# Projections of the local layers: one float32 product in place of three split float32r products

### What does this kernel compute?

```python
def _layer(x, wqkv, qs, ksc, wo, lg, lb, w1, b1, w2, b2):   # local layer, used twice
    h = shift_token(x)                       # second half of the channels from the token before
    q, k, v = jnp.split(h @ wqkv, 3, axis=-1)          # 128 -> 3 x 512
    q, k = l2norm(q) * qs, l2norm(k) * ksc             # 8 heads of 64
    q, k = rotary_xpos(q, k)
    o = local_attention(q, k, v)                       # windows of 64, one window back
    x = x + o @ wo
    h = shift_token(x)
    h = layernorm(h) * lg + lb
    a, g = jnp.split(h @ w1 + b1, 2, axis=-1)          # 128 -> 2 x 341
    return x + (a * gelu(g)) @ w2 + b2
```

### What does the change do?

The three matmuls on split parts become one float32 matmul from the unsplit operands. ScalarE copies the transposed activations to float32, VectorE no longer makes a remainder, and the split of the weights is gone; the weights of both layers lie in tiles of their own (`wqkv_l`, `w1_l`) and are loaded in the first part, that of the feed-forward still scaled by the norm's gain on ScalarE. The shifted load of item 1 moves ahead of the wait for the end of the first part and of the loads of small weights. The order of TensorE's work stays.

```diff
         def load_local():
-            sp.dma_start(wqkv_in[:, :], wqkv[0]).then_inc(kept["attn_in"], 16)
+            for l in range(LAYERS):
+                sp.dma_start(wqkv_l[:, l, :], wqkv[l]).then_inc(kept["attn_in"], 16)
...
-        def load_attention():
-            wait_apart(sp, attn_split, 1, passed_sp)
-            sp.dma_start(wqkv_in[:, :], wqkv[1]).then_inc(attn_in, 16)
...
+        wait_apart(sp, xT_ready, 1, passed_sp)
+        shift_tokens(sp, x_slot, seq_tiles(work, 1), x_loaded)
         wait_apart(sp, y_taken, STEPS, passed_sp)
         load_small()
-        load_attention()
...
-        def project_qk(n, t, i, users):
+        def project_qk(n, l, t, i, users):
             wait_freed(pe, users)
             if t == 0:
-                pe.wait_ge(hT_low, n + 1)
+                pe.wait_ge(hT_ready, n + 1)
                 if is_first(n):
                     pe.wait_ge(y_taken, STEPS)
-            multiply_parts(bank[:, QK_AT[i][t], :], lambda a: hT[:, a, t * P:(t + 1) * P],
-                           lambda b: wqkv_parts[:, b, i * INNER:(i + 1) * INNER]).then_inc(qk_ready[i], 1)
+                    pe.wait_ge(attn_in, 16 * LAYERS)
+            nc.tensor.matmul(bank[:, QK_AT[i][t], :], hT[:, t * P:(t + 1) * P], wqkv_l[:, l, i * INNER:(i + 1) * INNER],
+                             start=True, stop=True).then_inc(qk_ready[i], 1)
...
-            multiply_parts(bank[0:CHUNK, GATE_AT[c], :], lambda a: w1_parts[:, a, 1, c * CHUNK:(c + 1) * CHUNK],
-                           lambda b: h2T_parts[:, b, :]).then_inc(g_ready, 1)
+            nc.tensor.matmul(bank[0:CHUNK, GATE_AT[c], :], w1_l[:, l, 1, c * CHUNK:(c + 1) * CHUNK], h2T[:, :],
+                             start=True, stop=True).then_inc(g_ready, 1)
...
-        def split_attention():
-            act.wait_ge(attn_in, 32)
-            act.wait_ge(v_ready, 4 * NB)
-            for i in range(2):
-                act.wait_ge(qk_ready[i], 4 * NB)
-            for i in range(3):
-                nc.scalar.activation(wqkv_parts[:, 0, i * INNER:(i + 1) * INNER], wqkv_in[:, i * INNER:(i + 1) * INNER], ACT.Copy)\
-                    .then_inc(attn_high, 1)
...
-            nc.scalar.activation(hT[:, 0, :], bank[:, X_AT, :], ACT.Copy).then_inc(hT_high, 1)
+            nc.scalar.activation(hT[:, :], bank[:, X_AT, :], ACT.Copy).then_inc(hT_ready, 1)
...
-        def split_x(n):
-            if isinstance(n, int) and n == NB:
-                split_attention()
-            dve.wait_ge(hT_high, n + 1)
-            nc.vector.tensor_tensor(hT[:, 1, :], bank[:, X_AT, :], hT[:, 0, :].bitcast(F32), ALU.subtract).then_inc(hT_low, 1)
...
-        def take_low(n):
-            if isinstance(n, int) and n == NB:
-                split_feed()
-            dve.wait_ge(h3_high, n + 1)
-            nc.vector.tensor_tensor(h2T_parts[:, 1, :], bank[:, H3_AT, :], h2T_parts[:, 0, :].bitcast(F32), ALU.subtract).then_inc(h3_split, 1)
```

More of the change, by code:

```diff
@@ L138, in global_attention @@
     x_base = kept["late"][:, 2 * SEQ:3 * SEQ]
-    wqkv_in, wqkv_parts, w1_in, w1_parts = kept["wqkv_in"], kept["wqkv_parts"], kept["w1_in"], kept["w1_parts"]
+    wqkv_l, w1_in, w1_l = kept["wqkv_l"], kept["w1_in"], kept["w1_l"]
     table, mask_b, ident_b, x_slot_l = kept["table"], kept["mask_b"], kept["ident_b"], kept["x_slot"]
@@ L231, in _ @@
         load_local()
-        wait_apart(sp, kept["feed_split"], 1, passed_sp)
+        wait_apart(sp, kept["feed_high"], 1, passed_sp)
         wait_apart(sp, fold_done, 1, passed_sp)
@@ L495, in add_folded, with copy_mask @@
                                     ALU.add).then_inc(fold_done, 1)
[L497 to L511, removed]
+        def copy_mask():
+            dve.wait_ge(mask_in, 16)
+            nc.vector.tensor_copy(mask_b[:, :], mask0[:, :])
+            nc.vector.tensor_copy(ident_b[:, :], ident[:, :])
         def step(i, s, past, more):
             n = ROUND * i + s
-            if 4 <= past <= 8:
-                split_local(past)
+            if past == 8:
+                copy_mask()
             row_max(n, 0)
@@ L600, in exponent, with scale_local @@
             last.then_inc(exp_done, 1)
[L602 to L611, removed]
+        def scale_local():
+            act.wait_ge(kept["feed_in"], 32)
+            act.wait_ge(bias_in, 16 * 8 * LAYERS)
+            nc.scalar.activation(w1_l[:, 0, :, :], w1_in[:, :, :], ACT.Identity, scale=ln_l[:, 0, 0:1]).then_inc(kept["feed_high"], 1)
         def step(i, s, past, more):
             n = ROUND * i + s
-            if 3 <= past <= 6:
-                split_local(past)
+            if past == 6:
+                scale_local()
             if past:
@@ L841, in local_layers @@
     b1_l, ln_l = kept["b1_l"], kept["ln_l"]
-    attn_in, attn_high, attn_split, feed_in, feed_high, feed_split, x_loaded = (
-        kept[k] for k in ("attn_in", "attn_high", "attn_split", "feed_in", "feed_high", "feed_split", "x_loaded"))
+    attn_in, feed_in, feed_high, x_loaded = (kept[k] for k in ("attn_in", "feed_in", "feed_high", "x_loaded"))
     y_taken, ln_done, base_stored = kept["y_taken"], kept["ln_done"], kept["base_stored"]
@@ L852, in local_layers @@
     b2_l = sb("b2_l", [P, P])
-    hT = sb("hT", [P, 2, SEQ], F32R)
+    hT = sb("hT", [P, SEQ])
     squares = sb("squares", [P, 2, 2 * INNER])
@@ L873, in local_layers @@
     out_slot = sb("out_slot", [P, TILES, P])
-    h2T_parts = sb("h2T_parts", [P, 2, SEQ], F32R)
+    h2T = sb("h2T", [P, SEQ])
     gelu = sb("gelu", [CHUNK, 2, SEQ])
@@ L884, in local_layers @@
     xT_ready = sem("xT_ready")
-    hT_high, hT_low = sem("hT_high"), sem("hT_low")
+    hT_ready = sem("hT_ready")
     qk_ready = [sem("q_ready"), sem("k_ready")]
@@ L902, in local_layers @@
     h2_done, h3_ready = sem("h2_done"), sem("h3_ready")
-    h3_high, h3_split = sem("h3_high"), sem("h3_split")
+    h3_taken = sem("h3_taken")
     a_ready, g_ready = sem("a_ready"), sem("g_ready")
@@ L925, in load_x @@
         def load_x(n):
-            if is_first(n):
+            if isinstance(n, int) and n <= 1:
                 return
@@ L996, in _ @@
     def _(pe):
[L997 to L1000, removed]
         @if_there
@@ L1010, in project_qk, with project_v @@
         @if_there
-        def project_qk(n, t, i, users):
+        def project_qk(n, l, t, i, users):
             wait_freed(pe, users)
             if t == 0:
-                pe.wait_ge(hT_low, n + 1)
+                pe.wait_ge(hT_ready, n + 1)
                 if is_first(n):
                     pe.wait_ge(y_taken, STEPS)
-            multiply_parts(bank[:, QK_AT[i][t], :], lambda a: hT[:, a, t * P:(t + 1) * P],
-                           lambda b: wqkv_parts[:, b, i * INNER:(i + 1) * INNER]).then_inc(qk_ready[i], 1)
+                    pe.wait_ge(attn_in, 16 * LAYERS)
+            nc.tensor.matmul(bank[:, QK_AT[i][t], :], hT[:, t * P:(t + 1) * P], wqkv_l[:, l, i * INNER:(i + 1) * INNER],
+                             start=True, stop=True).then_inc(qk_ready[i], 1)
         @if_there
-        def project_v(n, t, users):
+        def project_v(n, l, t, users):
             wait_freed(pe, users)
             if t == 0:
-                pe.wait_ge(hT_low, n + 1)
+                pe.wait_ge(hT_ready, n + 1)
                 if is_first(n):
                     pe.wait_ge(y_taken, STEPS)
-            multiply_parts(bank[:, V_AT[t], :], lambda a: hT[:, a, t * P:(t + 1) * P],
-                           lambda b: wqkv_parts[:, b, 2 * INNER:3 * INNER]).then_inc(v_ready, 1)
+                    pe.wait_ge(attn_in, 16 * LAYERS)
+            nc.tensor.matmul(bank[:, V_AT[t], :], hT[:, t * P:(t + 1) * P], wqkv_l[:, l, 2 * INNER:3 * INNER],
+                             start=True, stop=True).then_inc(v_ready, 1)
         @if_there
@@ L1116, in up_gate, with up_value @@
         @if_there
-        def up_gate(n, c, users):
+        def up_gate(n, l, c, users):
             wait_freed(pe, users)
             if c == 0:
-                pe.wait_ge(h3_split, n + 1)
-            multiply_parts(bank[0:CHUNK, GATE_AT[c], :], lambda a: w1_parts[:, a, 1, c * CHUNK:(c + 1) * CHUNK],
-                           lambda b: h2T_parts[:, b, :]).then_inc(g_ready, 1)
+                pe.wait_ge(h3_taken, n + 1)
+                if isinstance(n, int) and n in (0, NB):
+                    pe.wait_ge(feed_high, 1 + n // NB)
+            nc.tensor.matmul(bank[0:CHUNK, GATE_AT[c], :], w1_l[:, l, 1, c * CHUNK:(c + 1) * CHUNK], h2T[:, :],
+                             start=True, stop=True).then_inc(g_ready, 1)
         @if_there
-        def up_value(n, c, users):
+        def up_value(n, l, c, users):
             wait_freed(pe, users)
             if c == 0:
-                pe.wait_ge(h3_split, n + 1)
-            multiply_parts(bank[0:CHUNK, VALUE_AT[c], :], lambda a: w1_parts[:, a, 0, c * CHUNK:(c + 1) * CHUNK],
-                           lambda b: h2T_parts[:, b, :]).then_inc(a_ready, 1)
+                pe.wait_ge(h3_taken, n + 1)
```

(75 more changed lines are left out.)

### What does the profiler show before the change?

The page is one execution under the profiler, slowest core; times in us unless marked ns, Lnnn a source line. Parts: engine busy times, 40 slices in busy tenths (PEclk is TensorE's granted clock), DMA queues, the critical chain, the costliest instruction groups (busy, mean ns, idle before and its releaser), DMA issues.

```text
span 3255.0 us, 76103 instructions
## 1 busy us (share of the span) xinstructions
PE 3106.8 (95%) x25752; PEld 2160.3 (66%) x25752; DVE 2340.1 (72%) x4232; ACT 2283.3 (70%) x6196; POOL 1785.7 (55%) x2282
## 2 busy tenths in 40 slices
PE   7999999999999999999999968999999999999996
PEld 4666666666656656656666646777777777777775
DVE  5777767777767767767777756777777877777773
ACT  5666666666666666666666636777777778888884
POOL 2444344344444434434434457777777777777773
PEclk9999999999999999999999989999999999999998
DMA  5000000000000000000000011111111111222211
GB/s 119 6 11 4 8 12 10 2 12 11 1 12 11 5 9 11 11 3 11 8 1 8 11 46 37 37 36 35 35 35 36 37 44 47 49 49 48 48 47 40
DMA packets 95339, 81.54 MB, mean 25 GB/s; under 512 B 47539, under 2 KB 84413, under 8 KB 92989
## 3 DMA queue, kind: packets, MB, share of 16 engines
q1 hardware_dynamic: 95036, 77.80, 9.7%
HBM read 19.08 MB, written 8.39 MB: 8 GB/s over the span
## 4 chain that ended last, share of the span: by engine, by line
PE 75%; DVE 13%; DMA 4%; issue 4%; ACT 1%; SPq 1%; POOL 1%; DVEq 0%; ACTq 0%; POOLq 0%
PE bank L322 15%; PE bank L340 15%; PE bank L313 13%; PE bank L999 10%; PE bank L262 8%; DMA late<-x_mid 4%; PE bank L350 4%; PE bank L1091 2%; DVE rot_sin L1405 2%; DVE rot L1401 2%; PE bank L1035 2%; PE bank L1043 2%; DVE sumsq L1415 2%; DVE negmax L1432 1%; PE bank L1065 1%
## 5 line engine op out<-in xcount | busy, mean ns | idle before, releaser
L658 POOL TENSOR_SCALAR probs<-probs,rec 128x512 f32<-128x512 f32 x1024 | 696.3, 693 | 973.7 <-DVE rec L449 953.9
L598 ACT ACTIVATE probs<-bank,negmax 128x512 f32<-128x512 f32 x1024 | 692.3, 684 | 321.2 <-DVE negmax L444 300.7
L444 DVE TENSOR_REDUCE negmax<-bank 128x2 f32<-128x1024 f32 x512 | 623.0, 1217 | 370.4 <-PE bank L313 370.4
L322 PEld LDWEIGHTS bank<-ident,probs 128*128 128x128 f32 x4096 | 452.8, 141 | 227.0 <-issue 169.0
L322 PE MATMUL bank<-ident,probs 128*128 128x128 f32 x4096 | 573.9, 278 | 12.5 <-issue 9.9
L340 PE MATMUL bank<-probsT,v 128*64 128x512 f32 x2048 | 498.1, 607 | 0.9 <-DVE late L474 0.9
L313 PE MATMUL bank<-kT,qT 64*128 64x512 f32 x3072 | 465.1, 420 | 1.6 <-DVE kT L439 1.4
L592 ACT ACTIVATE probsT<-bank 128x512 f32<-128x512 f32 x512 | 305.8, 597 | 225.9 <-PE bank L322 225.9
L313 PEld LDWEIGHTS bank<-kT,qT 64*128 64x128 f32 x3072 | 268.3, 186 | 229.1 <-issue 124.8
L1560 POOL TENSOR_TENSOR rot<-rot,rot_sin 128x1024 f32<-128x1024 f32 x128 | 303.9, 2374 | 167.5 <-DVE rot_sin L1405 164.1
L453 DVE COPY probsT<-bank 128x512 f32<-128x512 f32 x512 | 351.2, 686 | 39.2 <-PE bank L322 24.7
(11 more groups left out here) (120 smaller groups left out, 5221.4 us busy)
## 6 DMA issues: line engine op xcount, KB each, us to landing
v_mix<-v SPq DMA_DIRECT2D x32, 512.0 KB, 4.6
v_mix<-v SPq DMA_DIRECT2D x32, 384.0 KB, 6.0
x_slot<-in_L_attn_x SPq DMA_DIRECT2D x16, 256.0 KB, 2.9
work<-in_L_attn_x SPq DMA_DIRECT2D x8, 512.0 KB, 7.3
work<-late SPq DMA_DIRECT2D x16, 256.0 KB, 2.4
resid<-late SPq DMA_DIRECT2D x16, 256.0 KB, 2.1
x_slot<-work SPq DMA_DIRECT2D x32, 128.0 KB
late<-x_mid SPq DMA_DIRECT2D x32, 128.0 KB
```

What stands on the lines that cost most here:

```text
L322: last = nc.tensor.transpose(bank[:, 4 + h, k * P:(k + 1) * P], probs[:, t, h, k * P:(k + 1) * P], ident[:, :])
L444: nc.vector.tensor_reduce(negmax[:, t, :], bank[:, 2 * (t % 2):2 * (t % 2) + 2, :], AX_X, ALU.max, negate=True).then_inc(max_ready, 1)
L598: last = nc.scalar.activation(probs[:, t, h, :], bank[:, 2 * (t % 2) + h, :], ACT.Exp, bias=negmax[:, t, h:h + 1], accum_out=sums[:, t, h: ...
L658: nc.gpsimd.tensor_scalar(probs[:, t, h, :], probs[:, t, h, :], rec[:, t, h:h + 1], 1.0, ALU.mult, ALU.mult).then_inc(normed, 1)
```

### What were the times without the change?

| what | value |
|---|---|
| median of 3 executions (lowest to highest) | 3254.63 us (3250.75 to 3256.49) |
| the profiled execution, its own time | 3256.86 us |
| its span in the trace | 3255.0 us |
| busy over the span: PE, DVE, ACT, POOL | 3106.8, 2340.1, 2283.3, 1785.7 us |
| PE busy and granted clock, 1900 to 2400 us | 461.20 of 500 us, 0.96 |
| PE busy and granted clock, 2400 to 3100 us | 681.54 of 700 us, 1.00 |
| DVE and ACT busy, 2400 to 3100 us | 543.62 and 565.25 of 700 us |

### Did it help?

New time over old: 1.0118, so slower.

| | before | after |
|---|---|---|
| median, us | 3255.56 (3250.75 to 3257.73, 4 runs) | 3292.17 (3289.22 to 3293.83, 4 runs) |
| ratio | | 1.0118, interval 1.0106 to 1.0130 |
| span of the profiled execution, us | 3255.0 | 3289.6 |

The kernel became 1.2% slower. The page of the kernel after: busy time, share and instructions of each engine, then two of the costliest groups (columns as in the earlier trace rows).

The account below looks back on a forecast made before the run. The prediction took TensorE to bound the local part. Its terms, 3254.6 + 80 - 22 - 12, gave about 3300 us, 8 times in 10 between 3276 and 3324 us.

Parts of the forecast that it names:

- That TensorE bounds the local part and its time goes almost whole into the time: Local part, 2400 to 3100 us: TensorE busy 681.54 of 700 us; VectorE work that disappears is mostly off the path.
- The new product costs 0.14 us more, +80 us in all: Local layers' products: 0.87 us each against 0.73 us; 18 products in each of 32 items make 576, about +80 us.
- 22 us saved by the waits that go: TensorE's waits for item 1's shifted load (12.4 us) and hT's remainder (4.5 and 9.2 us): 22 of 26 us saved.
- Another 10 us from lighter queues and covered waits: Lighter VectorE and ScalarE queues, and waits inside a step that longer products now cover, give perhaps 10 us.
- 2 us from the first part: Splits dropped from the first part save perhaps 2 us.
- The way to the other side: A projection takes two 243 ns records, 0.49 us: 140 us saved, near 3080 us; faster by over 0.2% got chance 0.07.

### Why was the prediction right, and which of its sizes were off?

The main cause of the slowdown is the form of the product on TensorE, which bounds the second part of the program, the local layers. A float32 product of 512 columns takes 0.857 us of it, three float32r matmuls 0.73 us, and there are 576 such products. With three float32r matmuls put back and the rest of the change kept, the kernel took 3235.54 us instead of 3292.17. One step, from an item (one sequence in one of the two layers, 32 in all) to the next, took 39.83 us instead of 41.73 near the end of the local part (a late step) and 40.09 instead of 41.79 near its start (an early one). That test left the remainders out, so it computed something else, but TensorE did the same number of matmuls as in the kernel before: 39.28 us of busy time in a step, 39.35 before.

Point by point:

- *That TensorE bounds the local part and its time goes almost whole into the time* held. Of 0.124 us x 18 = 2.2 us a step, 1.9 us arrived in the late steps and 1.7 us in the early ones. The rest took the place of idle time that TensorE had inside a step (in a late step 0.53 us with three float32r matmuls, 0.22 us with the float32 product).
- *The new product costs 0.14 us more, +80 us in all*, from 0.87 us estimated for it. The direction was right, and so was the way to it, from float32 matmuls of 128 columns (226 ns a product) as a bound; the size was a little high. Measured are 0.857 us, 0.124 us more, 71 us. Of these, 55 us reached the time: 53.4 us from the first item's transposes to the last item's, and 1.9 us behind them.
- *22 us saved by the waits that go*: about 16 us were. The failing term is the load of item 1, whose wait was 12.4 us. The waits for the remainder of hT, the transposed activations, were 13.7 us in all, so at least 8.3 of the 22 us were counted for the load. Moved early in the kernel before and with nothing else changed, it shortened the way from item 0 to item 3 by 6.6 us, because TensorE then waited 6.3 us for GpSimd's work on item 0. In the changed kernel, taking the early load away cost 3.9 us of that stretch. The other part, the waits for the remainder of hT, was sized about right: leaving the splits of the second layer's weights out of the kernel before saved 7.5 us in one step and 0.9 us in another.
- *Another 10 us from lighter queues and covered waits* was too low. The lighter VectorE gave 0.05 us a step early and 0.2 us late, about 3 us in all. The covered waits are 71 - 55 = 16 us.
- *2 us from the first part*: not shown either way. The first part ended (first transpose of x) at 1884.16 us before and 1882.45 us after, but at 1879.64 us in a kernel that has the first part of before, so its spread between executions is larger than the term.
- *The way to the other side*, that a projection takes two float32 records of 512 columns at 243 ns each, was ruled out, and the reading of those records as two side by side was right. Records that use half of the array's columns start two at a time, 430 ns from one pair to the next; those that use all columns start singly, 429 ns apart.

From item 0 to item 31 the traces differ by 1279.83 - 1245.41 = 34.4 us. The kernel with three float32r matmuls stands between them: the product adds 53.4 us to it, and the rest of the change takes 19.0 us from the kernel before. Of these 19.0 us, 7.2 are in the way from item 0 to item 3 (the load alone gave 6.6), 8.6 in the two steps at the change of layers where the splits stood, and 3.1 in all other steps. They are parts of one difference and so must add up; that the causes are these rests on the runs in which the load or the splits alone were changed.

The terms of the prediction came to +46 us, and the two spans differ by 34.6 us. Of the 11 us between, 9 are the product term. The savings, 34 us forecast and 37 measured, came out near each other partly by luck: what the load gives was counted too high and the covered waits too low.

The Trainium skill, FP8 and Floating Point Precision, section TensorE Precision Notes, says that true float32 makes four passes through the array, of the high and low parts of both operands. The trace agrees roughly in time: 0.857 us for a product whose float32r matmul takes 0.24 us, so 3.5 times as long as one and 1.17 times as long as three. The four passes cannot be counted in it, as it has two records to a product.

### What carries over to other kernels?

Where TensorE bounds a pipeline, three float32r matmuls on split operands beat one float32 matmul of 512 columns (0.73 against 0.86 us here), and the remainders that VectorE makes for them are nearly free as long as it has slack: leaving them out gave 0.05 to 0.2 us a step of 40. Keep the parts of such a change that only remove a stall: resident weights without a split at the change of layers and the early load made the kernel 0.5% faster (0.3 to 0.6%) than before once the product kept its old form. About 3 of these 17 us are the remainders, which that test left out, so a version that makes them is still to be measured. And price a stall in a filling pipeline by the next wait behind it, not by its own length: here 12.4 us of idle time were worth 6.6 us, since 6.3 us came back as a wait for another engine.

### What did the runs show of the hardware?

In a full stream a float32 product of 512 columns takes 857 ns, 3.8 times the 226 ns of one of 128 columns. Worked out from the two, as an estimate, a column takes 1.64 ns and a product about 16 ns besides, so almost nothing of it is fixed cost. Four such products as float32r triples take 2.93 us, 244 ns for each matmul.

While the pipeline fills, TensorE runs partly at the lower of its two clock levels. In the kernel after, it stood idle for 6.96 us, within which the granted clock fell from 1.00 to 0.50, and its mean was 0.60 and then 0.68 in the two stretches there (stretch and its length, then busy us and instructions of PE, PE's weight loads, DVE, ACT and POOL, granted clock, DMA share, GB/s; a clock of 1.00 is 2.4 GHz throughout, 0.5 is 1.2 GHz):

```profile
1893.00:1901.00 8.00, 1.83 (x2) 0.79 (x3) 3.24 (x7) 0.00 (x0) 7.33 (x6) 0.60 0.28 88
1901.00:1907.00 6.00, 5.99 (x13) 2.52 (x11) 5.27 (x9) 2.88 (x5) 3.59 (x2) 0.68 0.30 87
```

The timeline of PE in the same place (start us, duration us, engine, line; in brackets the idle time before and what ended it):

```profile
1899.17 2.07 PE L993 MATMUL bank<-wqkv_l,hT 128*128 128x512 f32 x2 [6.96 <-DVE rot_sin L1354]
1901.03 5.52 PE L1004 MATMUL bank<-wqkv_l,hT 128*128 128x512 f32 x8
1906.39 0.60 PE L982 MATMUL bank<-ident,x_slot 128*128 128x128 f32 x4
1907.77 1.10 PE L993 MATMUL bank<-wqkv_l,hT 128*128 128x512 f32 x2 [0.78 <-ACT hT L1195]
1915.58 1.09 PE L1020 MATMUL bank<-ident,rot 128*128 128x128 f32 x4 [6.72 <-POOL rot L1568]
```

From 1899.17 to 1901.03 us the granted clock was 0.50, and the one product there took 1.86 us. The four products of v take 1906.39 - 1901.03 = 5.36 us, 1.34 us each, against 0.857 us at the full clock; the clock came back to 1.00 while they ran. The form of the product did not weigh more for it in this part of the kernel: from item 0 to item 3 it cost 2.6 us (111.07 against 108.48 us with three float32r matmuls), less than 36 products x 0.124 us = 4.5 us.
